# Attention feeding eight experts on one core of eight: a smaller k, weight slices issued singly, a third row buffer, and the last window on VectorE

## The chip, the cores and the metric

The kernel runs on all 8 cores of one Trainium2 chip. Each core takes 2048 of the 16384 tokens, with a halo of 128 on either side, and works alone; nothing passes between cores. The time is that of the slowest core, in microseconds (us) on the device. An engine's program is a queue: its instructions start in the order in which they are written, and a wait on a semaphore holds everything behind it.

## The reference

The input x has 2 sequences of 8192 tokens and 1024 features. One layer:

```python
x = _layernorm(x + _L0_attn_ref(x, w_qkv))      # windows of 128 queries, 16 heads of 64,
                                                # keys of the window and its two neighbours
x = _layernorm(x + _L0_ffn_ref(x, Wg, bg, W1, b1, W2, b2))
# ffn: softmax gate over 8 experts, the two best, their weights made to add up to 1;
# expert: gelu(x @ W1 + b1) @ W2 + b2, 1024 -> 4096 -> 1024
```

Windows at the ends of a sequence have neighbours that don't exist; their scores are masked.

## The kernel before

**Attention.** A core has NW = 16 windows of 128 queries. Tokens come in NCK = 9 chunks of 256 (x^T, `xt_s`, a ring of three). For each chunk, "fills" on TensorE (`fill`, L393) make k, v and q: 16 products of 256 columns or 8 of 512 columns into one of two PSUM banks, copied out by VectorE (`fill`, L637). v and q are kept in rings of three chunks; k is kept whole, `k_s`, 8 x 2304 elements a partition, over the tile `wB`. The main loop has NP = 128 steps, `it` = 8 w + p, one for each window w and pair p of heads. In a step TensorE does the scores of step it + 2 (`scores`, L425: two products of 384 columns, 64 rows each, one per head), the fills that the table `STEPS` gives the step (one in most steps; none of k, q or v after step 110), the transposes of the probabilities of it + 1 (`turn`) and the value products of it (`values`). VectorE takes the maxima (`maxima`), ScalarE the exponentials and the copy of the transposed probabilities. After every four steps half a window is done: VectorE scales it into `attn` (`scale`, L673).

**First norm.** GpSimd adds the half to the rows of x in `xpre` (`residual`, L310), VectorE takes the statistics (`moments`, L686), ScalarE makes 1/sqrt from them with two functions (`rstd`, L566), and GpSimd writes the normed window to `x1b` (`normalize`, L319). SyncE (L260) loads the rows and stores `x1b` to `x1rows` in HBM. `xpre` has two buffers; the load of window w waits until window w - 2 is normed. `x1b` has two as well; a norm waits for the store of window w - 2. In the fills "x" and "g" TensorE transposes a normed window (L417) and multiplies it with the gate's weights (L422); those of window 14 and 15 are the last: "x" of window 14 is in step 127 ahead of that step's value products, "g" of 14 and both of 15 are in `LAST`, behind the loop.

**Routing.** VectorE, with a few products on TensorE, finds each token's two experts and its place in 39 blocks of 128 rows, one expert each (L715 to L814). When `xid` is done and all stores have landed, GpSimd gathers the first block's rows (L351).

**Experts.** Each block takes 8 slices of the weights (`slot`, 0 to 7, 2 MB each), a unit per block and slice: `first_product`, gelu on ScalarE, `second_product`, sums on VectorE. When a slice's unit of one block is done, GpSimd loads that slice for the next block if the expert is another (L376). The first block's slices are loaded without the indirection, by GpSimd: 0, 1 and 2 at the start, behind all that attention needs (L307); 3, 4 and 5, whose places hold attention's weights, at step 112 (L337); 6 and 7, whose place holds k, when the last scores are done, after GpSimd's last add (L343). At the end the rows are gathered, summed and normed.

## Time and profile before

| | us |
|---|---|
| timed runs | 1743.32, 1751.38, 1874.67 (median 1751.38) |
| profiled execution | 1739.01 |
| its span, slowest core (core 5) | 1737.5 |
| spans of the eight cores | 1692.0 to 1737.5 |
| start of the first product | 15.8 |
| attention ends, first expert product begins | about 390, 444.7 |

The profile is of core 5. Its times are in microseconds from the first instruction, unless marked ns. PE is TensorE's products, PEld its weight loads, DVE VectorE, ACT ScalarE, POOL GpSimd, SP SyncE. The span is from the first to the last instruction; the execution's own time has 1.5 us around it. Ends of products are modelled, so distances between starts say more than durations.

### The profile page before, as it was taken

What the parts mean: (1) busy time and instruction counts of PE and PEld (TensorE: products, weight loads), DVE (VectorE), ACT (ScalarE), POOL (GpSimd) and SP (SyncE); (2) the same over time, 40 slices, a digit from 0 to 9 for tenths busy, and PEclk for the clock granted to TensorE, in tenths of its full rate; (3) what the DMA queues carried; (4) which work ended last, traced back from release to release, by engine and by line L of the source; (5) the groups of instructions that cost most, each with busy time, mean ns of one, the idle gap of its engine ahead of it and who ended that gap; (6) DMA issues with size and microseconds to landing.
All of it is one profiled execution on the core that took longest, in us unless ns stands there. A gap on an engine that the chain in (4) does not pass through costs nothing.

```text
span 1737.5 us, 43102 instructions; the slowest of 8 cores (1692.0 to 1737.5 us)
## 1 busy us (share of the span) xinstructions
PE 1473.6 (85%) x16361; PEld 1074.9 (62%) x16361; DVE 775.1 (45%) x1236; ACT 655.9 (38%) x2004; POOL 529.1 (30%) x496
## 2 busy tenths in 40 slices
PE   5999899861699999997998998999999999999400
PEld 3666666641567777775775775777776777777300
DVE  1577777754244343432433433434343433344147
ACT  0477777870133233332332332323333333333127
POOL 2023333322333333332332332333333333322350
PEclk9999999965799999999999999999999999999755
DMA  9942122197137767689799798787877786100396
GB/s 161 170 99 50 50 50 50 38 163 129 33 75 148 147 129 155 140 168 180 127 169 181 134 183 159 141 148 140 155 135 154 148 145 113 32 14 26 121 345 248
DMA packets 72150, 223.89 MB, mean 129 GB/s; under 512 B 40544, under 2 KB 41552, under 8 KB 63504
## 3 DMA queue, kind: packets, MB, share of 16 engines
q0 software_dynamic: 57072, 175.43, 55.1%
q1 hardware_dynamic: 14880, 45.70, 7.5%
q8 instruction: 138, 2.26, 0.5%
q14 instruction: 60, 0.49, 0.1%
HBM read 1392.02 MB, written 33.03 MB: 820 GB/s over the span
## 4 chain that ended last, share of the span: by engine, by line
PE 74%; DMA 11%; DVE 5%; issue 4%; ACT 3%; DVEq 1%; POOL 1%; ACTq 0%; SPq 0%; POOLq 0%
PE ps_h L521 31%; PE ps_y L532 30%; DMA w<-wf,wid 5%; PE ps_f L407 5%; PE ps_f L412 3%; DMA x1t<-x1rows 2%; ACT probs L556 2%; DMA wA<-wv 2%; PE ps_t L448 2%; DMA xpre<-xr 2%; DVE nmax L670 2%; DVE ya L852 1%; PE ps_s L433 1%; PE ps_x L509 1%; ACT pT L564 1%
## 5 line engine op out<-in xcount | busy, mean ns | idle before, releaser
L596 ACT ACTIVATE hT<-ps_h,b1s 128x128 bf16<-128x128 f32 x1248 | 356.7, 368 | 821.6 <-PE ps_h L521 720.8
L833 DVE TENSOR_TENSOR y_acc<-ps_y,y_acc 128x512 f32<-128x512 f32 x546 | 377.3, 692 | 644.8 <-PE ps_y L532 637.2
L521 PE MATMUL ps_h<-xb,w 128*128 128x128 bf16 x3744 | 236.4, 223 | 26.1 <-DMA w<-wf,wid 26.1
L521 PEld LDWEIGHTS ps_h<-xb,w 128*128 128x128 bf16 x3744 | 225.1, 100 | 46.2 <-issue 29.2
L532 PE MATMUL ps_y<-w,hT 128*128 128x512 bf16 x936 | 228.6, 380 | 14.2 <-issue 12.4
L521 PEld LDWEIGHTS ps_h<-xb,wA 128*128 128x128 bf16 x3744 | 218.8, 98 | 27.4
L521 PE MATMUL ps_h<-xb,wA 128*128 128x128 bf16 x3744 | 228.1, 219 | 0.0
L532 PE MATMUL ps_y<-wA,hT 128*128 128x512 bf16 x936 | 222.2, 380 | 1.4 <-issue 1.4
L376 POOL DMA_INDIRECT w<-wf,wid x114 | 112.8, 990 | 328.0 <-PE ps_y L532 193.6
L376 POOL DMA_INDIRECT wA<-wf,wid x114 | 112.9, 990 | 250.5 <-PE ps_y L532 210.6
L556 ACT ACTIVATE probs<-ps_s,nmax 128x384 bf16<-128x384 f32 x256 | 146.5, 577 | 73.2 <-DVE nmax L670 72.0
L521 PEld LDWEIGHTS ps_h<-xb,wB 128*128 128x128 bf16 x2496 | 147.3, 98 | 29.0 <-issue 11.3
L521 PE MATMUL ps_h<-xb,wB 128*128 128x128 bf16 x2496 | 154.7, 220 | 8.9 <-DMA wB<-wf,wid 8.8
L532 PEld LDWEIGHTS ps_y<-w,hT 128*128 128x128 bf16 x936 | 86.7, 98 | 106.2 <-issue 28.9
L532 PE MATMUL ps_y<-wB,hT 128*128 128x512 bf16 x624 | 148.5, 381 | 0.0
L407 PE MATMUL ps_f<-xt_s,wA 128*128 128x256 bf16 (+1 forms) x1152 | 132.9, 271 | 17.3 <-DMA wA<-wk 16.9
L532 PEld LDWEIGHTS ps_y<-wA,hT 128*128 128x128 bf16 x936 | 86.8, 98 | 85.4 <-issue 3.2
L376 POOL DMA_INDIRECT wB<-wf,wid x76 | 75.1, 988 | 205.7 <-PE ps_y L532 200.1
L670 DVE TENSOR_REDUCE nmax<-ps_s 128x2 f32<-128x768 f32 x128 | 122.0, 954 | 31.8 <-ACT probs L556 12.8
L407 PEld LDWEIGHTS ps_f<-xt_s,wA 128*128 128x128 bf16 x1152 | 104.9, 100 | 41.0 <-issue 29.6
L315 POOL TENSOR_TENSOR xpre<-xpre,attn 128x512 f32<-128x512 f32 x32 | 40.4, 1264 | 236.5 <-DVE attn L682 214.3
L564 ACT COPY pT<-ps_t 128x768 bf16<-128x768 bf16 x128 | 102.0, 797 | 4.8 <-PE ps_t L448 4.8
(117 smaller groups left out, 1100.8 us busy)
## 6 DMA issues: line engine op xcount, KB each, us to landing
yrows<-y_acc SPq DMA_DIRECT2D x39, 512.0 KB
xpre<-xr SPq DMA_DIRECT2D x16, 512.0 KB, 3.9
out<-yb SPq DMA_DIRECT2D x16, 512.0 KB, 3.0
wA<-wf POOLq DMA_DIRECT2D x3, 2048.0 KB
xt_s<-xT POOLq DMA_DIRECT2D x9, 512.0 KB, 6.6
w<-wf POOLq DMA_DIRECT2D x2, 2048.0 KB
x1rows<-x1b SPq DMA_DIRECT2D x16, 256.0 KB, 2.3
wB<-wf POOLq DMA_DIRECT2D x2, 2048.0 KB
```

The source lines that it names most:

```text
L315: e.tensor_tensor(out=xpre[:, w % 2, 512 * half:512 * half + 512], in0=xpre[:, w % 2, 512 * half:512 * half + 512], in1=attn[:, hb % 2, :] ...
L376: e.indirect_dma_start(out=slot[s], out_offset=None, in_=wfd[s], in_offset=bass.IndirectOffsetOnAxis(ap=wid[:, b + 1:b + 2], axis=0), boun ...
L407: mm = t.matmul(bank[:, 256 * i:256 * i + c1 - c0], wt[:, a, dc, 128 * i:128 * i + 128], xt_s[:, c % 3, dc, c0:c1], start=(dc == 0), stop= ...
L412: mm = t.matmul(bank[:], xt_s[:, c % 3, dc, 128 * a:128 * a + 128], wv_s[:, half, dc, :], start=(dc == 0), stop=(dc == 7))
L448: mm = t.transpose(ps_t[:, 384 * a + 128 * j:384 * a + 128 * j + 128], probs[:, n % 3, a, 128 * j:128 * j + 128], I_b)
L521: mm = t.matmul(ps_h[n % 2][:, fc, :], slot[s][:, 512 * dc + 128 * fc:512 * dc + 128 * fc + 128], xb[:, b % RX, dc, :], start=(dc == 0), s ...
L532: mm = t.matmul(ps_y[:, 2 * (n % 2) + dh, :], hT[:, n % 3, fc, :], slot[s][:, 4096 + 1024 * fc + 512 * dh:4096 + 1024 * fc + 512 * dh + 51 ...
L556: s.activation(out=probs[:, n % 3, a, :], in_=ps_s[:, 2 * (n % 2) + a, 0:384], func=AF.Exp, bias=nmax[:, n % 4, a:a + 1], scale=1.0, accum ...
L564: s.copy(out=pT[:, n % 3].rearrange("p a k -> p (a k)"), in_=ps_t[:, 0:768]).then_inc(pt_kept, 1)
L596: a = s.activation(out=hT[:, n % 3, fc, :], in_=ps_h[n % 2][:, fc, :], func=AF.Gelu, bias=b1s[:, b % RB, 4 * sl + fc:4 * sl + fc + 1])
L670: v.reduce_max(out=nmax[:, n % 4, :], in_=ps_s[:, 2 * (n % 2):2 * (n % 2) + 2, 0:384], axis=AX.X, negate=True).then_inc(max_done, 1)
L833: v.tensor_tensor(out=acc, in0=ps_y[:, 2 * (n % 2) + dh, :], in1=acc if s else slot[0][:, SLW + 512 * dh:SLW + 512 * dh + 512], op=ALU.add ...
```

## The change

k becomes a ring of three chunks over slot 7, so slot 6 is free from the start. Score products whose keys wrap around the ring's end are made in two parts, and the copy of a chunk of k waits for the scores that read the chunk it replaces. The slices 0, 1, 2 and 6 are issued by GpSimd one by one at steps 4, 20, 36 and 52; 3, 4 and 5 stay at step 112; 7 is issued after the last scores. `xpre` has three buffers: SyncE loads windows 0, 1 and 2 at the start and then window w + 3 when window w is normed, behind the store of w. The add of the last window's second half and the norm of the last window are done by VectorE, the norm between the last two pairs of fills.

```diff
--- before.py
+++ after.py
@@ -134,7 +134,7 @@
 
     xt_in, wk_in, wq_in, wv_in = sems("xt_in", 3), sems("wk_in", 4), sems("wq_in", 4), sems("wv_in", 2)
     cb_in, cf_in, mask_in, wg_in, bg_in, xr_in = (
-        sem("cb_in"), sem("cf_in"), sem("mask_in"), sem("wg_in"), sem("bg_in"), sems("xr_in", 2))
+        sem("cb_in"), sem("cf_in"), sem("mask_in"), sem("wg_in"), sem("bg_in"), sems("xr_in", 3))
     w_in = sems("w_in", NSL)
 
     fill_done, fill_kept = sem("fill_done"), sem("fill_kept")
@@ -180,13 +180,13 @@
     w1 = sb(stk_W, "w1", [128, SLW], BF16)
     w2 = sb(stk_W, "w2", [128, SLW], BF16)
     wA = sb(stk_W, "wA", [128, 3 * SLW], BF16)
-    wB = sb(stk_W, "wB", [128, 8 * XTOK], BF16)
-    slot = [w0[:], w1[:], w2[:], wA[:, 0:SLW], wA[:, SLW:2 * SLW], wA[:, 2 * SLW:3 * SLW],
-            wB[:, 0:SLW], wB[:, SLW:2 * SLW]]
+    w6 = sb(stk_W, "w6", [128, SLW], BF16)
+    w7 = sb(stk_W, "w7", [128, SLW], BF16)
+    slot = [w0[:], w1[:], w2[:], wA[:, 0:SLW], wA[:, SLW:2 * SLW], wA[:, 2 * SLW:3 * SLW], w6[:], w7[:]]
     wk_s = slot[3].rearrange("p (j c m) -> p j c m", j=4, c=8)
     wq_s = slot[4].rearrange("p (j c m) -> p j c m", j=4, c=8)
     wv_s = slot[5].rearrange("p (h c m) -> p h c m", h=2, c=8)
-    k_s = wB.ap().rearrange("p (o t) -> p o t", o=8)
+    k_s = slot[7][:, 0:8 * 768].rearrange("p (o t) -> p o t", o=8)
 
     stk_A = ExitStack()
     xt_s = sb(stk_A, "xt_s", [128, 3, 8, 256], BF16)
@@ -195,7 +195,7 @@
     probs = sb(stk_A, "probs", [128, 3, 2, 384], BF16)
     pT = sb(stk_A, "pT", [128, 3, 2, 384], BF16)
     attn = sb(stk_A, "attn", [128, 2, 512], F32)
-    xpre = sb(stk_A, "xpre", [128, 2, D], F32)
+    xpre = sb(stk_A, "xpre", [128, 3, D], F32)
     x1b = sb(stk_A, "x1b", [128, 2, D], BF16)
     x1T = sb(stk_A, "x1T", [128, 8, 128], BF16)
     mask_s = sb(stk_A, "mask_s", [128, 2, 384], BF16)
@@ -260,17 +260,13 @@
     def sync_program(e):
         e.dma_start(out=cf[:], in_=cfd).then_inc(cf_in, 16)
         e.dma_start(out=bg_s[:], in_=bgd).then_inc(bg_in, 16)
+        for w in range(3):
+            e.dma_start(out=xpre[:, w, :], in_=xrd[128 * w:128 * (w + 1), :]).then_inc(xr_in[w], 16)
         for w in range(NW):
-            if w >= 2:
-                e.wait_ge(x1_done, w - 1)
-                e.wait_ge(mv_done, w - 1)
-            e.dma_start(out=xpre[:, w % 2, :], in_=xrd[128 * w:128 * (w + 1), :]).then_inc(xr_in[w % 2], 16)
-            if w >= 1:
-                e.wait_ge(x1_done, w)
-                e.dma_start(out=x1d[128 * (w - 1):128 * w, :], in_=x1b[:, (w - 1) % 2, :]
-                            ).then_inc(x1_st[(w - 1) % 2], 16)
-        e.wait_ge(x1_done, NW)
-        e.dma_start(out=x1d[128 * (NW - 1):, :], in_=x1b[:, (NW - 1) % 2, :]).then_inc(x1_st[(NW - 1) % 2], 16)
+            e.wait_ge(x1_done, w + 1)
+            e.dma_start(out=x1d[128 * w:128 * (w + 1), :], in_=x1b[:, w % 2, :]).then_inc(x1_st[w % 2], 16)
+            if w + 3 < NW:
+                e.dma_start(out=xpre[:, w % 3, :], in_=xrd[128 * (w + 3):128 * (w + 4), :]).then_inc(xr_in[w % 3], 16)
         for b in range(NBLK):
             e.wait_ge(y_kept, 2 * AT[b, NSL - 1] + 2)
             e.dma_start(out=yd[128 * b:128 * (b + 1), :], in_=y_acc[:, b % RY, :]).then_inc(y_st[b % RY], 16)
@@ -304,16 +300,16 @@
             e.dma_start(out=slot[4][:, 2048 * j:2048 * (j + 1)], in_=wqd[j]).then_inc(wq_in[j], 16)
             if j == 0:
                 x_chunk(2)
-        for s in range(3):
+        def first_expert(s):
             e.dma_start(out=slot[s], in_=wfd[s][0:128, :]).then_inc(w_in[s], 16)
 
         def residual(hb):
             w, half = hb // 2, hb % 2
             if half == 0:
-                e.wait_ge(xr_in[w % 2], 16 * (w // 2 + 1))
+                e.wait_ge(xr_in[w % 3], 16 * (w // 3 + 1))
             e.wait_ge(nrm_done, hb + 1)
-            e.tensor_tensor(out=xpre[:, w % 2, 512 * half:512 * half + 512],
-                            in0=xpre[:, w % 2, 512 * half:512 * half + 512], in1=attn[:, hb % 2, :],
+            e.tensor_tensor(out=xpre[:, w % 3, 512 * half:512 * half + 512],
+                            in0=xpre[:, w % 3, 512 * half:512 * half + 512], in1=attn[:, hb % 2, :],
                             op=ALU.add).then_inc(res_done, 1)
 
         def normalize(w):
@@ -322,7 +318,7 @@
             if w >= 2:
                 e.wait_ge(x1_st[p], 16 * (w // 2))
                 e.wait_ge(fill_done, FILL_AT["x", w - 2, 0, 0] + 1)
-            e.tensor_scalar(out=x1b[:, p, :], in0=xpre[:, p, :], scalar1=mv[:, p, 0:1], scalar2=mv[:, p, 3:4],
+            e.tensor_scalar(out=x1b[:, p, :], in0=xpre[:, w % 3, :], scalar1=mv[:, p, 0:1], scalar2=mv[:, p, 3:4],
                             op0=ALU.subtract, op1=ALU.mult).then_inc(x1_done, 1)
 
         for it in range(NP):
@@ -334,15 +330,14 @@
                 c = it // 16 + 3
                 e.wait_ge(fill_done, max(FILL_AT[f] for f in FILL if f[1] == c - 3 and f[0] in "kvq") + 1)
                 x_chunk(c)
+            if it in (4, 20, 36, 52):
+                first_expert((0, 1, 2, 6)[it // 16])
             if it == NP - 16:
+                e.wait_ge(fill_done, max(FILL_AT[f] for f in FILL if f[0] in "kvq") + 1)
                 for s in (3, 4, 5):
-                    e.wait_ge(fill_done, max(FILL_AT[f] for f in FILL if f[0] in "kvq") + 1)
-                    e.dma_start(out=slot[s], in_=wfd[s][0:128, :]).then_inc(w_in[s], 16)
-        residual(2 * NW - 1)
+                    first_expert(s)
         e.wait_ge(sc_done, NP)
-        for s in (6, 7):
-            e.dma_start(out=slot[s], in_=wfd[s][0:128, :]).then_inc(w_in[s], 16)
-        normalize(NW - 1)
+        first_expert(7)
 
         def rows(b):
 
@@ -429,10 +424,13 @@
             if n >= 2:
                 t.wait_ge(exp_done, 2 * (n - 2) + 2)
             edge = w in (0, NW - 1)
+            at, first = 256 * (w // 2 % 3) + 128 * (w % 2), 256 - 128 * (w % 2)
+            parts = [(0, 384, at)] if at + 384 <= 768 else [(0, first, at), (first, 384, 0)]
             for a in range(2):
-                mm = t.matmul(ps_s[:, 2 * (n % 2) + a, 0:384],
-                              q_s[64 * a:64 * a + 64, c % 3, p, 128 * i:128 * i + 128],
-                              k_s[64 * a:64 * a + 64, p, 128 * w:128 * w + 384], start=True, stop=not edge)
+                for lo, hi, at in parts:
+                    mm = t.matmul(ps_s[:, 2 * (n % 2) + a, lo:hi],
+                                  q_s[64 * a:64 * a + 64, c % 3, p, 128 * i:128 * i + 128],
+                                  k_s[64 * a:64 * a + 64, p, at:at + hi - lo], start=lo == 0, stop=hi == 384 and not edge)
             if edge:
                 for a in range(2):
                     mm = t.matmul(ps_s[:, 2 * (n % 2) + a, 0:384], onek[64 * a:64 * a + 64, :],
@@ -640,7 +638,9 @@
             bank = ps_f[n % 2]
             v.wait_ge(fill_done, n + 1)
             if kind == "k":
-                v.tensor_copy(out=k_s[:, 2 * a:2 * a + 2, 256 * c:256 * c + 256],
+                if c >= 3:
+                    v.wait_ge(sc_done, 16 * c - 32)
+                v.tensor_copy(out=k_s[:, 2 * a:2 * a + 2, 256 * (c % 3):256 * (c % 3) + 256],
                               in_=bank.ap().rearrange("p (i t) -> p i t", i=2)).then_inc(fill_kept, 1)
             elif kind == "q":
                 c0, c1 = q_cols(c)
@@ -687,7 +687,7 @@
             w, half = hb // 2, hb % 2
             p = w % 2
             v.wait_ge(res_done, hb + 1)
-            v.bn_stats(out=bst[:, p, half, :], in_=xpre[:, p, 512 * half:512 * half + 512])
+            v.bn_stats(out=bst[:, p, half, :], in_=xpre[:, w % 3, 512 * half:512 * half + 512])
             if half:
                 v.drain()
                 if w >= 2:
@@ -708,8 +708,19 @@
             if it % 4 == 1 and it > 4:
                 moments(it // 4 - 1)
         scale(2 * NW - 1)
+        p, xi = (NW - 1) % 2, (NW - 1) % 3
+        v.wait_ge(nrm_done, 2 * NW)
+        v.tensor_tensor(out=xpre[:, xi, 512:1024], in0=xpre[:, xi, 512:1024], in1=attn[:, 1, :],
+                        op=ALU.add).then_inc(res_done, 1)
         moments(2 * NW - 1)
         for f in LAST:
+            if f == ("x", NW - 1, 0, 0):
+                v.wait_ge(x1_done, NW - 1)
+                v.wait_ge(rstd_done, NW)
+                v.wait_ge(x1_st[p], 16 * ((NW - 1) // 2))
+                v.wait_ge(fill_done, FILL_AT["x", NW - 3, 0, 0] + 1)
+                v.tensor_scalar(out=x1b[:, p, :], in0=xpre[:, xi, :], scalar1=mv[:, p, 0:1], scalar2=mv[:, p, 3:4],
+                                op0=ALU.subtract, op1=ALU.mult).then_inc(x1_done, 1)
             fill(f)
```

## Rows read from the trace of the kernel before

**Rows 1.** The page's busy time, share of the span and instructions of an engine
```profile
PE 1473.6 (85%) x16361; PEld 1074.9 (62%) x16361; DVE 775.1 (45%) x1236; ACT 655.9 (38%) x2004; POOL 529.1 (30%) x496
```

**Rows 2.** Two stretches: length, busy PE (x), PEld, DVE, ACT, POOL, clock, DMA share, GB/s
```profile
350.00:400.00 50.00, 25.40 (x260) 17.04 (x260) 21.08 (x33) 30.55 (x81) 12.37 (x9) 0.60 0.85 153
400.00:430.00 30.00, 4.24 (x55) 3.70 (x55) 14.36 (x46) 0.71 (x3) 7.95 (x5) 0.50 0.80 143
```

**Rows 3.** Chain that ended last, over the seam: start, duration (us), what
```profile
368.29 28.31 DMA xpre<-xr
...
398.04 3.79 POOL x1b L325
...
412.60 1.03 PE ps_f L417 x8
```

**Rows 4.** Timeline of SyncE's queue: start, duration, line, transfer
```profile
348.36 0.33 SPq L270 DMA_DIRECT2D x1rows<-x1b  x1
...
367.80 0.33 SPq L270 DMA_DIRECT2D x1rows<-x1b  x1
```

**Rows 5.** Timeline of GpSimd's queue: slices that it issues
```profile
10.26 1.73 POOL L308 DMA_DIRECT2D w<-wf  x3
...
353.78 1.67 POOL L340 DMA_DIRECT2D wA<-wf  x3
```

**Rows 6.** From issue to landing, x rows (L267), then stores of x1b (L270)
```profile
DMA to landing us min/median/max: 3.5/3.9/28.3
...
DMA to landing us min/median/max: 2.0/2.3/19.0
```

**Rows 7.** Timeline over the seam: start, duration, engine, line, instruction, idle before
```profile
382.44 0.69 DVE L682 TENSOR_TENSOR attn<-ps_av,lrcp 128x512 f32<-128x512 f32 x1 [0.17 <-DVE lrcp L678]
...
389.19 0.52 PE L463 MATMUL ps_av<-v_s,pT 128*128 128x64 bf16 x6
...
401.97 1.01 PE L417 MATMUL ps_f<-cb_s,x1b 128*128 128x128 bf16 x8 [12.25 <-POOL x1b L325]
...
404.13 0.69 DVE L682 TENSOR_TENSOR attn<-ps_av,lrcp 128x512 f32<-128x512 f32 x1 [0.17 <-DVE lrcp L678]
404.97 1.26 POOL L315 TENSOR_TENSOR xpre<-xpre,attn 128x512 f32<-128x512 f32 x1 [3.15 <-DVE attn L682]
...
407.86 0.20 ACT L571 ACTIVATE mv<-mv 128x1 f32<-128x1 f32 x1
...
436.70 1.13 POOL L351 DMA_INDIRECT xg<-x1rows,xid  x1 [24.25 <-DVE xid L790]
```

**Rows 8.** Groups of VectorE by form: busy us, mean ns
```profile
L852 DVE SCALAR_TENSOR_TENSOR ya<-ya,gw,x1t 128x1024 f32<-128x1024 f32 x16 | 20.6, 1284 | 41.4 <-DMA x1t<-x1rows 41.4
...
L778 DVE TENSOR_SCALAR mvals<-hotb,cf_s 128x1248 bf16<-128x1248 bf16 x1 | 0.5, 546 | 0.1
```

**Rows 9.** The page's DMA queues: packets, MB, share of 16 engines' span
```profile
q0 software_dynamic: 57072, 175.43, 55.1%
q1 hardware_dynamic: 14880, 45.70, 7.5%
```

**Rows 10.** The start: TensorE's wait, and x-row issues up to 10 us
```profile
37.31 16.77 PE L412 MATMUL ps_f<-wA,xt_s 128*128 128x512 bf16 x64 [4.54 <-DMA wA<-wv]
...
xpre<-xr SPq DMA_DIRECT2D x2, 512.0 KB, 8.9
```

**Rows 11.** Timeline of TensorE in mid-attention, one step and the next
```profile
218.43 0.34 PE L433 MATMUL ps_s<-wB,q_s 64*128 64x384 bf16 x2
218.70 1.92 PE L407 MATMUL ps_f<-xt_s,wA 128*128 128x256 bf16 x16
220.45 0.50 PE L448 MATMUL ps_t<-cb_s,probs 128*128 128x128 bf16 x6
220.79 0.34 PE L463 MATMUL ps_av<-v_s,pT 128*128 128x64 bf16 x6
```

**Rows 12.** Groups of TensorE by form, 100 to 340 us: busy us, mean ns
```profile
L448 PE MATMUL ps_t<-cb_s,probs 128*128 128x128 bf16 x564 | 46.8, 219 | 20.9 <-ACT pT L564 20.8
```

## The prediction

> **What bounds the kernel now.** I read the page first. TensorE is busy for 85% of the span [rows 1], and of the chain that ended last TensorE's work is the greater part. So the question is not which engine is slow but where TensorE stands still. The table by stretches answers it: from 350 to 400 us it is busy for 25.4 of 50 us, and from 400 to 430 us for 4.2 of 30, while the DMA engines are busy for 0.85 and 0.80 of the time [rows 2]. This is the seam between attention and the expert stage, and it is the only stretch on which all parts of the change bear.
>
> Next the chain of waits over the seam [rows 3]. It runs through a transfer of x rows (28.31 us), then through GpSimd's norm of window 14 (3.79 us), the same norm for window 15 and TensorE's transposes for window 15, which start at 412.60. After that comes the routing arithmetic on VectorE, which the change leaves alone. SyncE's order says why the transfer was late: the store of window 13 went out at 367.80 and the load of window 15's rows at 368.29 [rows 3, 4], because with two buffers it had to wait for window 13's norm. At 353.78 GpSimd had queued three weight slices, 2 MB each [rows 5], and the load shared the DMA engines with them. Such a load takes 3.9 us in the median and took 28.3 here; a store takes 2.3 and took 19.0 here [rows 6].
>
> The timeline gives the rest [rows 7]. At 389.71 (389.19 + 0.52) TensorE had finished all but the last group of attention. Only the transposes of window 14 and one group of value products were left, and they stood in TensorE's queue behind GpSimd's norm of window 14, which stood behind the add for which the rows were missing.
>
> **The change part by part.** I work out when the transposes of window 15 start, first with everything up to 389.7 us as it was.
>
> *Three row buffers.* The load of window 15's rows follows x1_done of window 12, so SyncE issues it at about 348.8, right behind that window's store at 348.36 [rows 4]. In the median 3.9 us it is there at 352.7, before the slices are queued at 353.78. The 28.31 us transfer leaves the chain. What is late next is the work itself. Attention's half for window 15 is ready at 383.13 [rows 7]; GpSimd adds (1.26 us [rows 7]) and norms window 14 (3.79 us), done by 388.4, before TensorE is free. So TensorE transposes window 14 at 389.75 instead of 401.97, which is 12.2 us earlier, and everything up to the last scaled half of attention follows at its old distance: that half started at 404.13 and would start at 391.9, end 392.6 [rows 7].
>
> *VectorE adds and norms the last window.* The add was GpSimd's; on VectorE a 128x512 f32 tensor_tensor takes 0.69 us [rows 7]. With the wait on its own result it ends at 393.5. Before, the add ended at 406.23 and ScalarE's second function at 408.06, 1.83 us later, with statistics, their aggregate and the first function in between [rows 7]; so 395.4. Then the norm: 3.79 us on GpSimd [rows 3]. No row shows this instruction on VectorE. The nearest above is the 128x1024 f32 scalar_tensor_tensor, 1.28 us; below it stands the 1248-element bf16 tensor_scalar, 0.55 us [rows 8]. I take 1.28, the same type and size, and keep 0.55 as the other end. With 0.3 us of hand-over it ends at 397.0 and the transposes start at 397.1, against 412.60: **15.5 us earlier**. The Trainium skill, page "VectorE: DVE Perf Modes", section "The perf-mode tier table", says that a tensor_scalar with f32 operands in SBUF runs at two elements a cycle; by that rule it would be nearer 0.6 us and the sum 0.7 us better.
>
> *What this norm waits for.* It stands in VectorE's queue ahead of the last two fills, and only TensorE's last transposes and the routing stand behind it. It waits for the store of window 13, issued at 367.80. At the 19.0 us of [rows 6] that has landed at 386.8, 8 us before it is asked for.
>
> *Slices one by one.* Slices 0, 1 and 2 leave the start, where they stood at the end of GpSimd's queue [rows 5] and held nothing up; they and slice 6 are issued at steps 4, 20, 36 and 52. Each costs GpSimd 0.58 us of issuing (1.73 for three [rows 5]); the adds and norms behind it on GpSimd have slack, as they wait for the scaled halves; so that is nothing. On the wire a slice takes about 11.5 us (2.1 MB at the 183 GB/s that 175.43 MB in 55.1% of the span give [rows 9]). The chunk of x^T that attention needs is issued two steps ahead of each slice in the same queue, and the next one 14 steps, some 35 us, after it: no collision. Loads and stores of rows that fall into a slice land after 19 to 28 us at worst, and the three buffers and two norm buffers give them about 15 steps of 2.4 us (eight steps lie between the stores at 348.36 and 367.80 [rows 4]), 36 us. Cost taken: 0. Slice 7 is issued at about 389 rather than together with slice 6 after the last add. The slices 3, 4 and 5 end near 395, slice 7 near 407. The stores of windows 14 and 15 share the engines with it and land by about 412; the gather that needs them came 24 us after the transposes of window 15 (436.70 [rows 7]) and would come at about 421. The cover is thus some 9 us.
>
> *One more load at the start.* The third load of rows (0.52 MB) goes out with the first two, while TensorE waits for weights, the last time until 37.31 [rows 10]. The SyncE queue moved 45.70 MB in 7.5% of the span [rows 9], 351 GB/s; so the load takes 1.5 us of all engines, and everything in the other queue comes later by as much: **+1.5 us** (0 if it fits into gaps, 2.9 if it moves at only the 183 GB/s of the other queue). The Trainium skill, page "DMA: Bandwidth & Descriptors", section "Queues, rings and completion order", says that each DMA engine takes turns between its queues packet by packet. Under that rule the small load is through early and pushes the weights back by its whole size; the trace agrees in kind, since the first two loads of rows, issued at 2 us, had landed 8.9 us later with the weights' queue full [rows 10]. By the rule the +1.5 stands; if the fuller queue went first it would be 0.
>
> *k as a ring of three chunks.* In windows 4, 5, 10 and 11 the keys wrap around, so 4 x 8 x 2 = 64 score products become two each, of 256 and 128 columns. At full clock the spacing of a 384-column product is 0.135 us (0.27 for two), of a 256-column one 0.109 (1.75 for 16), of a 128-column one 0.056 (0.34 for six) [rows 11]. A split costs 0.109 + 0.056 - 0.135 = 0.03 us. TensorE sets the pace in 12 of 16 steps of a chunk (those with a fill of 16 products), so 48 x 0.03 = **+1.5 us**; the ends are 0 and, if each extra product cost the 0.22 us that one takes by itself [rows 12], 64 x 0.22 = 14 us. The new wait on sc_done ahead of the k copies costs nothing: VectorE has just done the maxima of step it + 2, which waited for a later count of the same semaphore. The copy of one chunk of k holds nothing else back.
>
> **Sum:** -15.5 + 1.5 + 1.5 = -12.5 us. Behind the seam nothing is touched: the expert stage takes as long as before and starts that much earlier. The profiled execution took 1739.0 us (span 1737.5), so it would take 1726.5. The timed runs shown are 1743.3, 1751.4 and 1874.7, median 1751.4; taken off that median it is 1738.9. I put the forecast between the two, nearer the median, at **1734 us**.
>
> **The rivals.**
> First, the wait changes hands (0.08). If the store of window 13 doesn't land until the slices are through, and slice 7 now follows them without a gap, VectorE's norm waits until about 409. The transposes of window 15 then start near 410.5, a gain of 2 us, or 1737 for the profiled execution and 1749 at the median. For it speaks that the load took 28.3 us, to the end of the slices; against it that the store, issued earlier, took 19.0.
> Second, the split scores are dear (0.07). At 0.22 us each they cost 14 us, and -15.5 + 1.5 + 14 = 0: 1739, or 1751 at the median. Against it speaks the even spacing of the products in the rows.
> Third, slower (0.04): the slices in mid-attention stop it. The place is GpSimd's queue: the norm of window w waits for the store of window w - 2; if such a store took more than the 15 steps that it has, some 36 us, the norm would hold GpSimd, then the adds behind it, then the two buffers of scaled attention, VectorE and TensorE. If attention stood for the whole of each slice, that is 4 x 11.5 = 46 us, less 12.5: 1772, or 1785 at the median. It makes the kernel slower from 3.2 us lost per slice on. Against it speaks 19.0 us for a store under three slices at once.
> Fourth, more comes of it than I see (0.03): the seam's waits had a cost further on, and over 35 us are won. No row supports it; I leave it for what I overlooked.
> That leaves 0.78 for the forecast.
>
> **How the numbers follow.** The forecast's own bounds are -16.2 (fast norm, no cost at the start) to -7 (2.9 at the start, splits at a third of the way to their upper end). On base times of 1739 to 1751 that is 1723 to 1744. The first two rivals reach to 1751. The range of 1718 to 1753 takes them in with 2 to 5 us for the base's own scatter. About 2% is what a measurement of this kernel can tell from no change; that is 35 us, and only the third and fourth cases get there: faster 0.03, within 0.93, slower 0.04.
>
> **What would show each step.** The load of window 15's rows is issued near 350 and lands in about 4 us. GpSimd has no wait of its own for it. VectorE has one 128x512 add and one 128x1024 tensor_scalar of 0.55 to 1.3 us near 397. The transposes of window 15 start near 400 (397.1 + 3), and the first product of the expert stage 12 to 13 us earlier than before. The first products start 1.5 us later. The chunk of windows 4 and 5 lasts 0.7 us longer than its neighbours. A wait of VectorE for a store ahead of the norm would prove the first rival. The forecast would be wrong if the gain at the seam were there and did not arrive at the end, or if the stores landed after 420.

## The result, and the profile after

The changed kernel takes 1729.15 us (median of 4 runs, 1725.33 to 1729.89), the one before 1748.22 beside it; the ratio is 0.9896, with an interval of 0.9861 to 0.9931. In a longer comparison later (label `again`, 12 runs of the changed kernel, 17 of the one before) it was 1737.37 against 1750.66, a ratio of 0.9928 [0.9897, 0.9958], or 12.6 us. Single executions in which the chip held cores at a lower clock reach up to 1921 us and are left out of the ratios, while the plain medians given here and below include them. So the time falls by some 0.7 to 1%, which is within 2%. The sum said 12.5 us and the forecast 1734 us; the two medians stand on either side of it.

The page of the changed kernel, slowest core 1: its first line, the busy line of TensorE, and the second DMA queue.

```profile
span 1723.8 us, 43225 instructions; the slowest of 8 cores (1674.1 to 1723.8 us)
...
PE 1472.5 (85%) x16425; PEld 1074.9 (62%) x16425; DVE 775.0 (45%) x1238; ACT 656.1 (38%) x2004; POOL 524.8 (30%) x494
...
q1 hardware_dynamic: 14880, 45.70, 7.3%
```

TensorE does as much work as before [rows 1], with 64 products more (the split scores). VectorE has two instructions more and GpSimd two fewer. What changed is where TensorE stands still. The seam is read on core 5, the core of the profile before. Its table by stretches (length, then busy PE, PEld, DVE, ACT, POOL with counts, clock, DMA share, GB/s):

```profile
350.00:400.00 50.00, 30.31 (x300) 20.50 (x298) 26.20 (x42) 32.28 (x87) 14.79 (x10) 0.56 0.94 169
400.00:430.00 30.00, 5.56 (x69) 4.64 (x70) 19.35 (x80) 0.22 (x1) 5.25 (x6) 0.50 0.36 73
```

From 350 to 400 us TensorE is busy for 30.3 us where it was 25.4 [rows 2]. From 400 to 430 VectorE has 19.4 us of work instead of 14.4, since the routing arithmetic starts earlier, and the DMA engines, which were busy for 0.80 of that stretch, are for 0.36. The timeline of the same core over the seam (start, duration, engine, line, instruction, idle before):

```profile
349.88 0.44 SPq L269 DMA_DIRECT2D xpre<-xr  x1
...
385.66 1.26 POOL L311 TENSOR_TENSOR xpre<-xpre,attn 128x512 f32<-128x512 f32 x1 [9.40 <-DVE attn L682]
...
386.91 3.78 POOL L321 TENSOR_SCALAR x1b<-xpre,mv 128x1024 bf16<-128x1024 f32 x1
...
390.76 7.87 SPq L267 DMA_DIRECT2D x1rows<-x1b  x2
...
391.67 1.04 PE L412 MATMUL ps_f<-cb_s,x1b 128*128 128x128 bf16 x8
...
394.66 0.69 DVE L713 TENSOR_TENSOR xpre<-xpre,attn 128x512 f32<-128x512 f32 x1
...
396.98 0.20 ACT L569 ACTIVATE mv<-mv 128x1 f32<-128x1 f32 x1
397.43 0.81 DVE L722 TENSOR_SCALAR x1b<-xpre,mv 128x1024 bf16<-128x1024 f32 x1 [0.87 <-ACT mv L569]
398.36 0.78 PEld L412 LDWEIGHTS ps_f<-cb_s,x1b 128*128 128x128 bf16 x8 [4.36 <-issue]
398.39 1.01 PE L412 MATMUL ps_f<-cb_s,x1b 128*128 128x128 bf16 x8 [4.31 <-DVE x1b L722]
...
422.32 1.09 POOL L346 DMA_INDIRECT xg<-x1rows,xid  x1 [31.06 <-DVE xid L801]
```

The load of window 15's rows goes out at 349.88. GpSimd's add for window 14 waits for VectorE's attention half and for no transfer. The transposes of window 14 start at 391.67 instead of 401.97 [rows 7] and have no wait ahead of them. VectorE's add and norm take 0.69 and 0.81 us, and the transposes of window 15 start at 398.39, where they started at 412.60 [rows 3]. The gather moves from 436.70 to 422.32 [rows 7].

How long the transfers took, three answers for single lines of the same core, by the landing line: the load of rows at 349.9, the store of window 14 at 390.8, the store of window 15 at 398.3.

```profile
DMA to landing us min/median/max: 3.9/3.9/3.9
...
DMA to landing us min/median/max: 17.6/17.6/17.6
...
DMA to landing us min/median/max: 12.0/12.0/12.0
```

The load that took 28.3 us under the slices takes 3.9. The stores still fall among the slices and land at 408.4 and 410.3, 12 us before the gather needs them. Of all 16 stores of `x1b` on this core:

```profile
DMA to landing us min/median/max: 2.1/2.8/18.8
```

The longest, 18.8 us, is that of window 13, for which VectorE's norm would have had to wait. It was issued at 369.4 and landed at 388.2, 9 us before the norm began.

### The profile page after: what moved, and what is told of

Same layout as the page of the kernel before. It is cut to its first block, busy times and chain, and to the rows that moved or that the text cites. A ratio compares the mean times of both kernels' runs of the same rounds, so it can differ in the third digit from the quotient of the medians.

```text
span 1723.8 us, 43225 instructions; the slowest of 8 cores (1674.1 to 1723.8 us)
## 1 busy us (share of the span) xinstructions
PE 1472.5 (85%) x16425; PEld 1074.9 (62%) x16425; DVE 775.0 (45%) x1238; ACT 656.1 (38%) x2004; POOL 524.8 (30%) x494
## 4 chain that ended last, share of the span: by engine, by line
PE 73%; DMA 12%; DVE 5%; ACT 4%; issue 4%; DVEq 1%; POOL 0%; ACTq 0%; POOLq 0%; SPq 0%
PE ps_h L519 30%; PE ps_y L530 29%; DMA w<-wf,wid 8%; PE ps_f L402 5%; PE ps_f L407 3%; ACT probs L554 2%; PE ps_t L446 2%; DMA x1t<-x1rows 2%; DMA wA<-wv 2%; DVE nmax L670 2%; ACT pT L562 1%; PE ps_s L431 1%; DVE ya L863 1%; PE ps_x L507 1%; PE ps_av L461 1%
## 5 line engine op out<-in xcount | busy, mean ns | idle before, releaser
L519 PE MATMUL ps_h<-xb,w 128*128 128x128 bf16 x6240 | 392.5, 222 | 45.2 <-DMA w<-wf,wid 43.1
L519 PEld LDWEIGHTS ps_h<-xb,w 128*128 128x128 bf16 x6240 | 373.6, 100 | 85.6 <-issue 50.7
L530 PE MATMUL ps_y<-w,hT 128*128 128x512 bf16 x1560 | 374.4, 380 | 8.5 <-issue 7.1
L371 POOL DMA_INDIRECT w<-wf,wid x190 | 187.9, 989 | 524.0 <-PE ps_y L530 381.0
L530 PEld LDWEIGHTS ps_y<-w,hT 128*128 128x128 bf16 x1560 | 143.2, 98 | 154.5 <-issue 22.2
L519 PEld LDWEIGHTS ps_h<-xb,wA 128*128 128x128 bf16 x3744 | 218.8, 98 | 27.4
L402 PE MATMUL ps_f<-xt_s,wA 128*128 128x256 bf16 (+1 forms) x1152 | 132.8, 271 | 19.7 <-DMA wA<-wk 18.5
L402 PEld LDWEIGHTS ps_f<-xt_s,wA 128*128 128x128 bf16 x1152 | 104.5, 99 | 43.4 <-issue 32.1
L311 POOL TENSOR_TENSOR xpre<-xpre,attn 128x512 f32<-128x512 f32 x31 | 39.2, 1264 | 218.1 <-DVE attn L682 218.1
L446 PE MATMUL ps_t<-cb_s,probs 128*128 128x128 bf16 x768 | 67.6, 227 | 40.8 <-ACT pT L562 37.2
L844 DVE TENSOR_TENSOR y_acc<-ps_y,w 128x512 f32<-128x512 f32 x78 | 54.0, 692 | 87.2 <-PE ps_y L530 87.2
L446 PEld LDWEIGHTS ps_t<-cb_s,probs 128*128 128x128 bf16 x768 | 53.2, 101 | 57.7 <-issue 50.1
L407 PE MATMUL ps_f<-wA,xt_s 128*128 128x512 bf16 x288 | 69.1, 389 | 5.3 <-DMA wA<-wv 5.3
```

What stands on the lines that cost most here:

```text
L311: e.tensor_tensor(out=xpre[:, w % 3, 512 * half:512 * half + 512], in0=xpre[:, w % 3, 512 * half:512 * half + 512], in1=attn[:, hb % 2, :] ...
L371: e.indirect_dma_start(out=slot[s], out_offset=None, in_=wfd[s], in_offset=bass.IndirectOffsetOnAxis(ap=wid[:, b + 1:b + 2], axis=0), boun ...
L402: mm = t.matmul(bank[:, 256 * i:256 * i + c1 - c0], wt[:, a, dc, 128 * i:128 * i + 128], xt_s[:, c % 3, dc, c0:c1], start=(dc == 0), stop= ...
L407: mm = t.matmul(bank[:], xt_s[:, c % 3, dc, 128 * a:128 * a + 128], wv_s[:, half, dc, :], start=(dc == 0), stop=(dc == 7))
L446: mm = t.transpose(ps_t[:, 384 * a + 128 * j:384 * a + 128 * j + 128], probs[:, n % 3, a, 128 * j:128 * j + 128], I_b)
L519: mm = t.matmul(ps_h[n % 2][:, fc, :], slot[s][:, 512 * dc + 128 * fc:512 * dc + 128 * fc + 128], xb[:, b % RX, dc, :], start=(dc == 0), s ...
```

## The experiments

The table holds what the experiments are read by. Absolute instants are means over the profiled cores whose granted clock was full in early attention; distances are means over all eight. "w13 to w14" runs from the start of window 13's transposes to that of window 14's; "product" is the first product of the expert stage. The last column compares the spans core by core: the median over the runs with a full clock, less that of the kernel before (32 such executions), averaged over the cores. It moves by 1 or 2 us from one set of runs to the next; for lastdve, poollast and splitall only one to three executions stand behind most of the cores, so these three are rough.

| kernel | first v product | w13 to w14 | w14 to w15 | w15 to product | w13 to product | product at | spans, core by core |
|---|---|---|---|---|---|---|---|
| before | 37.9 | 34.0 | 10.6 | 32.2 | 76.8 | 445.7 | 0 |
| after | 39.8 | 20.2 | 6.7 | 32.2 | 59.0 | 429.8 | -13.3 |
| again | 39.9 | 20.0 | 6.7 | 32.1 | 58.9 | 430.0 | -12.7 |
| rows3 | 38.6 | 20.0 | 10.7 | 32.1 | 62.8 | 432.6 | -12.2 |
| lastdve | 37.0 | 32.8 | 6.7 | 32.0 | 71.5 | 439.0 | -7.8 |
| poollast | 38.7 | 20.2 | 10.7 | 32.0 | 62.8 | 432.9 | -9.4 |
| noring | 38.8 | 19.9 | 6.7 | 32.4 | 59.1 | 428.6 | -15.6 |
| slices | 39.1 | 20.2 | 6.7 | 32.2 | 59.2 | 429.1 | -14.6 (one execution) |
| splitall | 39.2 | 19.9 | 6.7 | 32.2 | 58.8 | 430.1 | -13.0 |
| rows_late | 34.2 | 20.1 | 6.7 | 32.1 | 58.9 | 424.4 | -19.9 |
| third_late | 38.0 | 20.2 | 6.7 | 32.2 | 59.0 | 428.1 | -12.7 (one execution) |
| warm | 39.2 | 18.6 | 6.5 | 32.8 | 57.8 | 426.7 | -18.0 |
| warm_late | 35.5 | 18.6 | 6.5 | 32.6 | 57.7 | 422.4 | -20.7 |

**rows3** is the kernel before with the three row buffers alone.

```diff
-    xpre = sb(stk_A, "xpre", [128, 2, D], F32)
+    xpre = sb(stk_A, "xpre", [128, 3, D], F32)
...
+        for w in range(3):
+            e.dma_start(out=xpre[:, w, :], in_=xrd[128 * w:128 * (w + 1), :]).then_inc(xr_in[w], 16)
         for w in range(NW):
...
+            e.wait_ge(x1_done, w + 1)
+            e.dma_start(out=x1d[128 * w:128 * (w + 1), :], in_=x1b[:, w % 2, :]).then_inc(x1_st[w % 2], 16)
+            if w + 3 < NW:
+                e.dma_start(out=xpre[:, w % 3, :], in_=xrd[128 * (w + 3):128 * (w + 4), :]).then_inc(xr_in[w % 3], 16)
```

> The kernel before with one part of the change alone: three row buffers (the load of window w+3 follows the store of w). k stays whole, the slices where they were, the last window on GpSimd. Theory (the row load was the larger part of the seam): the load of window 15's rows lands in about 4 us before the slices are queued; window 14's transposes start about 11 us earlier than before (12.2 less 1.1 to 1.5 for the third load at the start), and window 15's 10.6 us after them, as before; time about 11 us under the kernel before. Rival (the wait changes hands, here to GpSimd's norm that waits for the store of window 13): window 15's transposes gain under 4 us and so does the time.

Window 13 to window 14 falls from 34.0 to 20.0 us, by 14.0 where 12.2 was expected, and the first product comes 13.1 us earlier. The timeline of rows3, core 4:

```profile
384.26 1.26 POOL L311 TENSOR_TENSOR xpre<-xpre,attn 128x512 f32<-128x512 f32 x1 [8.87 <-DVE attn L678]
...
397.00 3.78 POOL L321 TENSOR_SCALAR x1b<-xpre,mv 128x1024 bf16<-128x1024 f32 x1 [1.35 <-ACT mv L567]
...
400.92 1.01 PE L413 MATMUL ps_f<-cb_s,x1b 128*128 128x128 bf16 x8 [8.24 <-POOL x1b L321]
```

The wait for the rows is gone; what is left is GpSimd's norm of window 15, for which TensorE waits 8.24 us. The spans fall by 12.2 us core by core, but the timed comparison of the slowest core gave a ratio of 0.9974 [0.9918, 1.003] (plain medians 1750.04 and 1757.33), which by itself shows nothing. The reason stands in the section on the hardware.

**lastdve** is the kernel before with VectorE's add and norm of the last window alone, and two buffers.

```diff
-        residual(2 * NW - 1)
         e.wait_ge(sc_done, NP)
...
-        normalize(NW - 1)
...
+        v.tensor_tensor(out=xpre[:, xi, 512:1024], in0=xpre[:, xi, 512:1024], in1=attn[:, 1, :],
+                        op=ALU.add).then_inc(res_done, 1)
         moments(2 * NW - 1)
         for f in LAST:
+            if f == ("x", NW - 1, 0, 0):
...
+                v.tensor_scalar(out=x1b[:, p, :], in0=xpre[:, xi, :], scalar1=mv[:, p, 0:1], scalar2=mv[:, p, 3:4],
+                                op0=ALU.subtract, op1=ALU.mult).then_inc(x1_done, 1)
             fill(f)
```

> The kernel before with the other part alone: VectorE adds and norms the last window, two row buffers, everything else as before. Theory (the parts add up: 3.9 us from this one, whatever happens to the load): window 14's transposes start where they did (about 402), window 15's 6.7 us after them instead of 10.6; time about 4 us under the kernel before. Rival (the norm on VectorE pays only because the stores land early there): the norm waits for a store that shares the engines with the slices, and the distance is 10 us or more; no gain.

Window 14 to window 15 falls from 10.6 to 6.7 us, 3.9. The whole seam is 5.3 shorter, as window 13 to 14 also came out 1.2 us shorter, which the edit doesn't explain. The wait for the rows stays, as the timeline of lastdve, core 4, shows:

```profile
411.05 1.26 POOL L315 TENSOR_TENSOR xpre<-xpre,attn 128x512 f32<-128x512 f32 x1 [21.66 <-DMA xpre<-xr]
412.30 3.78 POOL L325 TENSOR_SCALAR x1b<-xpre,mv 128x1024 bf16<-128x1024 f32 x1
...
416.22 1.01 PE L415 MATMUL ps_f<-cb_s,x1b 128*128 128x128 bf16 x8 [11.24 <-POOL x1b L325]
...
422.90 1.01 PE L415 MATMUL ps_f<-cb_s,x1b 128*128 128x128 bf16 x8 [4.30 <-DVE x1b L720]
```

The timed runs (1746.6, 4 of them) gave no interval. The spans say -7.8, more than the 4 us expected. The first product says -6.7; of these 3.9 are the edit's, 1.2 the shorter window 14 and 0.9 an earlier start, which the edit doesn't touch.

**poollast** is the changed kernel with the last window back on GpSimd.

```diff
+        residual(2 * NW - 1)
         e.wait_ge(sc_done, NP)
         first_expert(7)
+        normalize(NW - 1)
...
-        v.tensor_tensor(out=xpre[:, xi, 512:1024], in0=xpre[:, xi, 512:1024], in1=attn[:, 1, :],
-                        op=ALU.add).then_inc(res_done, 1)
```

> The changed kernel with the last window's add and norm given back to GpSimd; the third row buffer, the ring and the single slices stay. Theory: window 14's transposes start where the changed kernel has them, window 15's 10.6 us later instead of 6.7; 3.9 us slower than the changed kernel, some 10 to 11 us faster than the kernel before. Rival (the two parts share one gain, as GpSimd has time to spare once the load is early): the distance falls to 7 to 8 us by itself and the time is within 1 us of the changed kernel.

The seam is rows3's to two tenths: 20.2, 10.7, 62.8 against 20.0, 10.7, 62.8. So the norm on VectorE is worth 3.8 to 4.0 us with the rows in time, and the same 3.9 with the rows late: the two parts add. The timed runs (1776.91, 6 of them) gave no interval; the spans say -9.4.

**noring** has three buffers and VectorE's last window, and neither the ring for k nor the single slices: rows3 and lastdve together.

> The kernel before with the three row buffers and the last window on VectorE, and nothing else: k whole, no split scores, slices 0, 1, 2 at the start and 6, 7 together after the last scores. Theory (the seam is shortened by the two parts alone, and the ring with its single slices buys nothing): from window 13's transposes to the first expert product 59 us as in the changed kernel (before 76.8); the time within 2 us of the changed kernel. Rival (the ring matters, as 6 and 7 together stand in the way of the last stores and of the gather): that stretch is 2 to 10 us longer, with TensorE or GpSimd waiting for the gathered rows or the stores.

The seam is 59.1 us against 59.0 of the changed kernel, the first product comes at 428.6 against 429.8, and the time is 1733.73 against 1749.98, 0.9887 [0.9836, 0.9938]. The ring and the early slices thus buy nothing that these runs can show; the spans, -15.6 against -13.3 and -12.7, lean the other way by 2 to 3 us. All that was won comes from two edits: one more row buffer and two instructions moved to VectorE.

**slices** is the changed kernel, ring included, with the slices where they were.

```diff
+        for s in range(3):
+            first_expert(s)
...
-            if it in (4, 20, 36, 52):
-                first_expert((0, 1, 2, 6)[it // 16])
...
+        first_expert(6)
         first_expert(7)
```

> The changed kernel with slices 0, 1 and 2 at the start again and 6 together with 7 at the end; ring, rows and VectorE's part stay. Theory: nothing changes at the start, since the three slices stand behind all that attention needs in the same queue, and the seam stays at 59 us if the last stores land before the gather at about 422; the chunk of x^T issued at 69 us lands some 40 us later as it did before, just before it is needed. Rival: the early slices had cost the start something, and moving them is what hid the third row load; then the first transposes of x1 come later by over 1 us.

The seam is 59.2 us, and the one execution took 1732.35. When the slices are loaded doesn't matter, in either direction.

**splitall** makes the score products in two parts, as after, in every window and not only where the ring wraps: all 256 of them, where the change splits 64.

```diff
-            parts = [(0, 384, at)] if at + 384 <= 768 else [(0, first, at), (first, 384, 0)]
+            parts = [(0, 256, at), (256, 384, at + 256)] if at + 384 <= 768 else [(0, first, at), (first, 384, 0)]
```

> The changed kernel with the score products of all 16 windows made in two parts (256 and 128 columns) instead of those of four windows only: 256 splits, not 64. Theory A, by the spacing of the rows (0.03 us a split where TensorE sets the pace): the 12 other windows cost some 4 us more, each window 0.3 to 0.4 us longer. Theory B, from the changed kernel's trace, where the windows with splits are as long as the others within 0.1 us: nothing, within 1 us. Rival (an extra product costs its own 0.22 us): 192 x 0.22 = 42 us slower.

The transposes, once a window, time the windows. TensorE's timeline of the changed kernel, core 6:

```profile
149.42 0.62 PE L412 MATMUL ps_f<-cb_s,x1b 128*128 128x128 bf16 x8
...
169.68 0.62 PE L412 MATMUL ps_f<-cb_s,x1b 128*128 128x128 bf16 x8
...
210.20 0.62 PE L412 MATMUL ps_f<-cb_s,x1b 128*128 128x128 bf16 x8
...
230.47 0.62 PE L412 MATMUL ps_f<-cb_s,x1b 128*128 128x128 bf16 x8
```

TensorE's groups by form of the same core show that the first of these two windows has its scores in two parts and the second has them whole (first 149.42 to 169.68, then 210.20 to 230.44):

```profile
L431 PE MATMUL ps_s<-w,q_s 64*128 64x256 bf16 x18 | 2.6, 277 | 0.0
L431 PE MATMUL ps_s<-w,q_s 64*128 64x128 bf16 x18 | 2.0, 218 | 0.0
...
L431 PE MATMUL ps_s<-w,q_s 64*128 64x384 bf16 x18 | 3.0, 333 | 0.0
```

and the table by stretches of the same two windows:

```profile
149.42:169.68 20.26, 18.52 (x229) 14.01 (x225) 15.30 (x24) 15.63 (x43) 7.39 (x5) 1.00 0.43 84
...
210.20:230.44 20.24, 18.43 (x210) 13.84 (x208) 15.26 (x24) 15.61 (x43) 6.30 (x3) 1.00 0.63 128
```

Both windows last 20.3 us, and TensorE is busy for 18.5 and 18.4 of them. The timeline of splitall, core 6, where every window is split, has the same distance at the second place, 20.3 us:

```profile
208.47 0.62 PE L412 MATMUL ps_f<-cb_s,x1b 128*128 128x128 bf16 x8
...
228.77 0.62 PE L412 MATMUL ps_f<-cb_s,x1b 128*128 128x128 bf16 x8
```

Over the whole of attention, from the first v product to window 13's transposes, the mean of the cores is 331.0 us both before (no split) and after (64), and 332.2 on the four cores of splitall that had the full clock (256). So the 64 splits of the change cost nothing that can be seen, and 192 more at most some 1 us. The timed runs (1754.29, 4 of them) gave no interval.

**rows_late** holds back all three first loads of rows until TensorE has done the fills of the start.

```diff
         e.dma_start(out=bg_s[:], in_=bgd).then_inc(bg_in, 16)
+        e.wait_ge(fill_done, len(FIRST))
         for w in range(3):
```

> The changed kernel with all three first row loads held back until the first 18 fills are done (about 57 us). Theory (each load of 0.5 MB at the start puts attention back by its time on the wire): the first v product starts 3 to 4.5 us earlier than in the changed kernel (about 36 instead of 39.8), window 13's transposes as much earlier, and the time falls by 3 to 4 us, which makes it the fastest so far. Rival (the load fits into gaps, and the 1.9 us by which the changed kernel starts later are scatter): the first v product stays within 1 us of 39.8.

The first v product starts at 34.2 us and the first expert product at 424.4, 5.4 earlier than after. TensorE's timeline at the start, of rows_late, core 5:

```profile
33.98 15.66 PE L408 MATMUL ps_f<-wA,xt_s 128*128 128x512 bf16 x64 [4.33 <-DMA wA<-wv]
```

and of the changed kernel, core 5:

```profile
39.77 16.87 PE L407 MATMUL ps_f<-wA,xt_s 128*128 128x512 bf16 x64 [4.32 <-DMA wA<-wv]
```

The wait for the v weights is as long, everything ahead of it is 5.8 us shorter. That is more than the 3 to 4.5 us expected, but warm_late, which holds the loads back too, has its first v product at 35.5, 3.8 us before that of warm. One kernel's start thus scatters by about 1 us. Timed, it is 1729.19, 0.9866 [0.9816, 0.9917] of the kernel before.

**third_late** holds back the third load alone.

```diff
         for w in range(3):
+            if w == 2:
+                e.wait_ge(fill_done, len(FIRST))
```

> The changed kernel with only the third of the first row loads held back until 18 fills are done. Theory (the start pays for each load alike): a third of what holding back all three gave, the first v product 1.5 to 1.9 us before the changed kernel's 39.8. Rival (it is not the load's bytes but that the queue of the weights takes turns with a second queue at all): nearly nothing, within 0.5 us.

The first v product moves from 39.8 to 38.0, by 1.8 us, a third of rows_late's 5.6. Such a difference between two kernels is uncertain by about 1 us, so all kernels of the table are better grouped by their loads at the start. With two loads (before, lastdve, third_late) the first v product is at 37.0 to 38.0, with three (eight kernels) at 38.6 to 39.9, with none (rows_late, warm_late) at 34.2 and 35.5. The means are 37.6, 39.2 and 34.8: each of the three loads, the two of the kernel before too, puts the start of attention back by some 1.5 us.

**warm** gives TensorE products of 384 columns that nobody reads, late in attention and in the seam, to see what the lower clock there costs.

```diff
+        def idle(bank, n):
+            for _ in range(n):
+                t.matmul(bank[:, 0:384], I_b, cb[:, 0:384], start=True, stop=True)
...
+            if 110 < it < NP - 1 and not STEPS[it]:
...
+                idle(ps_f[n % 2], 4)
...
+        t.wait_ge(fill_kept, len(FILL))
+        idle(ps_f[1], 14)
         t.wait_ge(m_done, 1)
...
+        idle(ps_f[1], 26)
```

> The changed kernel with products of 384 columns that nobody reads, put where TensorE waits: four in each of the last steps of attention that have no fill, 14 and 26 around the ranks, a few between the last table products, 14 before the first expert block. It tests what bounds the seam now. Theory (TensorE runs there at 1.2 GHz, granted clock 0.5, and its transposes of 0.80 instead of 0.49 us are links of the chain in every step): with the clock kept up, window 13's transposes come some 3 us earlier, each of the two last windows is 2 to 3 us shorter, the first expert product starts 8 to 10 us earlier and the first unit takes 1.8 instead of 3.3 us; time 8 to 11 us less. Rival (VectorE and ScalarE are the chain there, TensorE only follows): within 2 us of the changed kernel, or slower as the extra products stand before real ones.

The table by stretches of warm, core 5 (the third number from the right is the granted clock):

```profile
360.00:380.00 20.00, 15.25 (x172) 9.03 (x169) 11.34 (x17) 16.14 (x45) 6.30 (x3) 0.92 1.02 164
380.00:400.00 20.00, 11.18 (x122) 6.81 (x121) 10.64 (x21) 8.42 (x23) 5.60 (x3) 0.84 1.00 175
400.00:430.00 30.00, 18.35 (x139) 11.90 (x138) 18.16 (x75) 0.21 (x1) 6.75 (x7) 0.73 0.43 93
```

and of the changed kernel, core 5, the first two of these stretches (its third stands above, at 0.50):

```profile
360.00:380.00 20.00, 14.36 (x128) 8.95 (x127) 10.50 (x17) 15.34 (x42) 6.30 (x3) 0.50 0.99 167
380.00:400.00 20.00, 10.30 (x102) 7.30 (x100) 9.60 (x16) 9.34 (x25) 5.60 (x3) 0.50 1.02 177
```

The clock stays at 0.92 and 0.84 where it was 0.50, the lower of its two levels, 1.2 against 2.4 GHz. The first product came only 3.1 us earlier, against the 8 to 10 that I expected. By the table 1.6 of that are window 14, and the stretch from window 15 to the first product is 0.6 us longer. In the seam's chain of waits of warm, core 5, the products are the smaller part:

```profile
384.92 0.18 PE ps_s L436 x2
385.26 0.97 DVE nmax L684
...
386.37 0.39 ACT probs L568
...
386.85 0.76 ACT probs L568 x3
387.60 0.70 ACT pT L576
388.44 0.50 PE ps_t L446 x6
388.93 0.17 PE ps_av L461 x6
```

One round of it is 0.97 + 0.39 + 0.76 + 0.70 us of VectorE and ScalarE and 0.85 of TensorE; at the lower clock the six transposes alone took 0.80 where they take 0.50 here. What a full clock can give here is a few tenths a step. Timed, it is 1728.22, 0.9862 [0.9823, 0.9901].

**warm_late** is warm and rows_late together, and **again** the changed kernel once more, beside it on one chip.

> The changed kernel with both findings: the first three row loads held back until 18 fills are done (this moved the first expert product 5.4 us earlier) and the unread products of 384 columns where TensorE waits (3 us earlier). Theory (they touch different stretches, so they add up): first expert product near 421 to 422, 8 us before the changed kernel's 429.8; the time 6 to 8 us under the changed kernel's. Rival (a start that is earlier by 5 us only ends in longer waits for weights in the expert stage): the first product is early, and the time is within 3 us of the changed kernel.

> The changed kernel as it is, again, so that it has the same chip and the same runs of the kernel before beside it as the next kernel. Theory (the seam is worth 15 to 16 us, the rest of the first 18 us was which core happened to be the slowest): first expert product near 430, 15 to 16 us before that of the kernel before; ratio 0.989 to 0.993. Rival (18 us or more are real, and something in the expert stage is shorter as well): ratio 0.989 or less, and expert stages shorter than the kernel before's on cores without pauses.

The first product comes at 422.4 us, 7.4 before the changed kernel's. warm_late takes 1726.32 (6 runs, 1722.66 to 1735.17), 0.9872 [0.9833, 0.9912] of the kernel before, where the changed kernel is 0.9928 [0.9897, 0.9958] in the same set. It is the lowest median of that set, though the two intervals touch; core by core it is 8 us ahead of again (-20.7 against -12.7). The two findings don't add up in full: the first product gains 7.4 us where they gave 5.4 and 3.1 alone, and rows_late alone, one line more than the changed kernel and no unread products, already has -19.9 in the spans, warm alone -18.0. again itself came out as expected, with the first product at 430.0 and a ratio of 0.9928.

## Why the prediction came out, step by step

*The three row buffers* (forecast 12.2 us). On core 5 the transposes of window 14 came 10.3 us earlier though those of window 13 came 1.6 us later (370.90 against 369.29), so the edit gave 11.9 there. rows3 shows by itself that this edit does it: 14.0 us on the mean of the cores, as most of the other cores had waited longer for the rows than core 5. The load landed in 3.9 us, and the cover named for it held.

*VectorE's last window* (forecast 3.3). On core 5 it is 10.63 less 6.72, 3.9 us; lastdve and poollast give the same on either side. The term was short by 0.6 us, most of it because the norm on VectorE was put at 1.28 us, the upper of the two nearest rows, and took 0.81. The Trainium skill, page "VectorE: DVE Perf Modes", section "The perf-mode tier table", puts a tensor_scalar on f32 in SBUF at two elements a cycle, from which I had estimated 0.6 us; the 0.81 us measured lies nearer to this than to 1.28. A row of the right size but of another operation was the worse guide.

*The store ahead of the norm.* The norm waited 0.87 us, for ScalarE; the store had landed 9 us before. The rival in which the wait passes to the store of window 13 did not occur.

*The third load at the start* (forecast +1.5). It is +1.9 from before to after, 1.8 back with third_late, and +1.5 when all kernels are grouped by their loads. The Trainium skill, page "DMA: Bandwidth & Descriptors", section "Queues, rings and completion order", says that an engine alternates between its queues packet by packet; by that each load pushes the weights back by its whole size. The trace agrees: the first two loads cost 1.4 us each in the means and the third 1.5. It does not single out the taking of turns, since any order in which the loads' bytes go ahead of the last weights would cost as much.

*The ring of k* (forecast +1.5): this step failed, as the splits cost nothing. The chunk of windows 4 and 5 was to last 0.7 us longer; it lasts as long as the others, and with four times as many splits the windows last as long too. The spacing of two products in one step was taken as a price that each step pays in full. The price itself, 0.03 us, also mixed two kinds of row: the 0.135 us is the spacing of a score product of 64 rows, while 0.109 and 0.056 are those of products of 128 rows [rows 11]. At the score products' own spacing per column, two parts of 256 and 128 columns would come to the same 0.135, an estimate that no run tests by itself. The step that I took to be paced by TensorE has room: in the two windows shown under splitall TensorE is busy for 18.5 of 20.3 us with split scores and for 18.4 with whole ones. Whether the extra products go into that room or cost nothing in themselves, the runs don't tell apart. The rival that they would be dear, at 0.22 us each, falls too.

*The slices one by one* (forecast 0): right. slices and noring show that they can be put back at no loss, and nothing stalled in mid-attention.

*The sum.* Of -12.2, -3.3, +1.5 and +1.5 the runs make, on the mean of the cores, -17.8 for the seam, +1.9 at the start and 0 for the splits: 15.9 us at the first product of the expert stage (445.7 to 429.8), and 14.2 on core 5. So the sum of 12.5 was 3.4 us too small there. The spans core by core give 12.7 to 13.3, and that the timed gain of the longer comparison, 12.6 us, meets the 12.5 so closely is in part luck: a seam worth more than the forecast, and some 3 us that these spans don't show.

Where those 3 us are is open. It need not be the expert stage, of which the forecast said that it "takes as long as before". On the four cores with hardly a pause in either trace (0, 2, 4 and 6; the last section has the pauses) it lasted 4.3 us less, 0.5, 4.3 and 0.6 us more. The mean span of the profiled executions fell by 17.0 us, from 1714.8 to 1697.9. The 12.7 to 13.3 are taken against the medians of 32 executions of the kernel before, this one among them; their mean is 1711.9, and of the others only the spans are known. The first comparison showed 19 us between the medians and the second 13; what moves the slowest core by that much stands in the last section.

*The time.* The sum was taken off two base times and the forecast of 1734 us put between the results, 1726.5 and 1738.9. The measured medians, 1729.15 and 1737.37, lie there too, but with the slowest core moving by several us for reasons outside the change, that does not bear out the terms. The instants in the traces bear out three of the four and refute the one for the ring.

## What to carry to other kernels

Look for the small load that was issued in the shadow of large ones: its buffer, not its size, decides when it goes out, and one more buffer moved it ahead of them for 12 to 14 us. The other side of it is the start, where each load of rows that attention did not yet need put the weights back by some 1.5 us; one line that holds them back won 5.4 us at the first expert product. An edit that frees a slot or spreads transfers is worth nothing where no one waits for them; the kernel with neither ran as fast. Where only the slowest of several cores is timed, compare the cores one by one and the instants inside the profile, since a part worth 12 us on each core could be lost in the timed ratio.

## What the hardware showed

**A small load behind large ones.** 512 KB took 28.3 us before, and 27.4 in lastdve, beside three slices of 2 MB, and 3.9 ahead of them; a store of 256 KB took 18.8, 17.6 and 12.0 under the last slices and 2.8 in the median.

**A clock held down on two cores.** In rows3 the profiled execution took 1750.15 us and core 1 was the slowest, with a span of 1748.6. The table by stretches of rows3, core 1:

```profile
120.00:160.00 40.00, 38.50 (x367) 27.10 (x365) 27.07 (x41) 28.36 (x75) 12.93 (x7) 0.81 0.16 41
```

and of rows3, core 2, in the same execution:

```profile
120.00:160.00 40.00, 36.43 (x412) 27.21 (x410) 30.50 (x46) 31.10 (x84) 13.15 (x7) 1.00 0.22 55
```

Core 1 has a granted clock of 0.81 for more than 100 us of early attention and makes 367 products where core 2 makes 412. Windows last 22.3 us instead of 20.3, and the first expert product comes 17 us later (450.06 against 433.00). The profiled executions of lastdve, poollast and splitall have it as well, on one pair of cores or two, while the other cores of the same die are at 1.00. It hides a gain of this size: of the eight executions of rows3 in its ratio, core 1's span is 1748 to 1754 us in four and 1731 to 1739 in the four others, and the kernel before's is 1748.4 in the median. No run here shows what sets it off.

**Short pauses on some cores.** Core 5's span fell by 42 us (1737.5 to 1695.5), three times what the seam gave. Its expert stage took 1191.7 us before and 1167.5 after, in which nothing was changed. But the profiled execution was unlike most: over the 32 executions of the kernel before, the median span of core 5 is 1707.0 us and that of core 1 1748.4, against 1737.5 and 1732.4 here. TensorE's timeline of the kernel before, core 5, in that stage:

```profile
476.67 0.38 PE L532 MATMUL ps_y<-wA,hT 128*128 128x512 bf16 x1
477.41 0.38 PE L532 MATMUL ps_y<-wA,hT 128*128 128x512 bf16 x1 [0.36 <-issue]
...
478.14 1.46 PE L532 MATMUL ps_y<-wA,hT 128*128 128x512 bf16 x6 [0.35 <-issue]
```

and the sum over its waits:

```profile
PE ps_y L532 <- issue: 13.8, 42, 0.9
```

These pauses of 0.35 us wait for nothing that the profile shows. Their sum, 13.8 us, is part of the 24 us by which this stage was longer; the rest has no such line. After the change core 5 has none, and cores 1 and 3 have them, core 3 with an expert stage of 1181.6 us where it had 1162.5. The waits of the changed kernel, core 3:

```profile
PE ps_y L530 <- issue: 13.2, 39, 1.0
```

Cores without them in both, as 0, 4 and 6, differ by less than 5 us. They occur without the change (noring has them on 1, 2 and 3), and by the spans above it seems that the cores that have them differ between executions of one kernel as well. They follow on GpSimd's issuing a gather of rows, one of biases and one of weights back to back: on both cores every product behind such a pause (42 and 39) starts 3.9 to 4.7 us after the first of the three. But the changed kernel's core 5 issues 32 such groups and has no pause, so the group is not enough, and no run took it away. The pauses move the slowest core by several us, in either direction. That is the likely reason why the first ratio was better than the second, but it is argued from the spans and not shown by a run.
